# Scaling expert results by their choice's weight in the expert loop instead of in the final sums

## What was changed

Each dispatched row carries one more word, the weight of its choice (the DVE writes it beside the row, POOL waits for that). In the expert loop the DVE multiplies each tile of results by the weights that came with its rows, before the store. The final sums are plain additions: in the last half's four groups, the DVE does two additions of a whole group for three groups, POOL does both for the first one, and ACT has none. The output of POOL's group is stored second.

```diff
-ROW = D + 1
+ROW = D + 2
...
-        xgi = [x_[:, D:ROW].bitcast(i32) for x_ in xg]
+        xgi = [x_[:, D:D + 1].bitcast(i32) for x_ in xg]
+        xgp = [x_[:, D + 1:ROW] for x_ in xg]
...
@@ block.sync
-                for q in range(h * HQ, (h + 1) * HQ):
-                    sp.wait_ge(s_o, q + 1)
+                for q in (range(HQ), (HQ + 1, HQ) + tuple(range(HQ + 2, NT // SG)))[h]:
+                    if q == HQ:
+                        sp.wait_ge(s_ol, 2)
+                    else:
+                        sp.wait_ge(s_o, q + 1 - h)
                     sp.dma_start(out_t[q], xres[q]).then_inc(s_out, 16)
@@ block.scalar
-            for q in range(HQ, NT // SG):
-                act.wait_ge(s_yr[q], 16)
-                for b in range(SG):
-                    t = q * SG + b
-                    last = actv(yin[q][:, b, 1, :], yin[q][:, b, 1, :], ACT.Copy, scale=gk[:, t:t + 1, 1])
-                last.then_inc(s_o2, 1)
@@ block.gpsimd
                     pool.wait_ge(s_pd, (h + 1) * UNITS)
+                    pool.wait_ge(s_pw, h + 1)
...
             for i in range(10, MT):
                 store(i)
+            q = HQ
+            pool.wait_ge(s_yr[q], 16)
+            pool.wait_ge(s_xr, 16 * (NT // SG))
+            pool.sem_inc(s_turn, 1)
+            g.tensor_tensor(xres[q], xres[q], yin[q][:, :, 0, :], ALU.add).then_inc(s_ol, 1)
+            pool.wait_ge(s_ol, 1)
+            g.tensor_tensor(xres[q], xres[q], yin[q][:, :, 1, :], ALU.add).then_inc(s_ol, 1)
@@ block.vector
                     v.tensor_tensor(selb[:, :, :], sel1[:, :, :], sel2[:, :, :], ALU.add).then_inc(s_sel, 1)
+                    for j in range(UNITS):
+                        need(dve, s_disp[j], 64 * h)
+                    v.tensor_copy(pay[:, :, :, D + 1], gk[:, mine, :].rearrange("p t k -> p k t")).then_inc(s_pw, 1)
...
             def first_choice(t):
-                v.scalar_tensor_tensor(xres[q][:, b, :], yin[q][:, b, 0, :], gk[:, t:t + 1, 0], xres[q][:, b, :],
-                                       ALU.mult, ALU.add).then_inc(s_o1, 1)
+                v.tensor_tensor(xres[q][:, b, :], yin[q][:, b, 0, :], xres[q][:, b, :], ALU.add).then_inc(s_o1, 1)
             def second_choice(t):
-                one = v.scalar_tensor_tensor(xres[q][:, b, :], yin[q][:, b, 1, :], gk[:, t:t + 1, 1], xres[q][:, b, :],
-                                             ALU.mult, ALU.add)
+                one = v.tensor_tensor(xres[q][:, b, :], yin[q][:, b, 1, :], xres[q][:, b, :], ALU.add)
...
-                v.tensor_tensor(yb[ring(i)], PS[4 + i % 2][:, 0:D], b2s[:, bass.ds(e, 1), :].rearrange("p e f -> p (e f)"), ALU.add).then_inc(s_y, 1)
+                v.tensor_tensor(yb[ring(i)], PS[4 + i % 2][:, 0:D], b2s[:, bass.ds(e, 1), :].rearrange("p e f -> p (e f)"), ALU.add).then_inc(s_yu, 1)
+                dve.wait_ge(s_yu, i + 1)
+                v.tensor_scalar(yb[ring(i)], yb[ring(i)], xgp[ring(i)], None, ALU.mult).then_inc(s_y, 1)
                 between_tiles(i)
-            for q in range(HQ, NT // SG):
+            for q in range(HQ + 1, NT // SG):
                 dve.wait_ge(s_yr[q], 16)
-                for b in range(SG):
-                    first_choice(q * SG + b)
-                dve.wait_ge(s_o1, (q + 1) * SG)
-                dve.wait_ge(s_o2, q - HQ + 1)
+                v.tensor_tensor(xres[q], xres[q], yin[q][:, :, 0, :], ALU.add).then_inc(s_o2, 1)
+                dve.wait_ge(s_o2, q - HQ)
                 v.tensor_tensor(xres[q], xres[q], yin[q][:, :, 1, :], ALU.add).then_inc(s_o, 1)
```

More of the change, by code:

```diff
@@ L257, in build @@
         s_pd = sem("row_targets_written")
+        s_pw = sem("row_weights_written")
         s_turn = sem("pool_turns")
@@ L274, in build @@
         s_dn = sem("down_product")
+        s_yu = sem("result_unweighted")
         s_y = sem("result_ready")
@@ L278, in build @@
         s_o1 = sem("first_choice_added")
-        s_o2 = sem("second_choice_scaled")
+        s_o2 = sem("group_first_added")
+        s_ol = sem("pool_group_steps")
         s_o = sem("output_ready")
@@ L841, in row_targets @@
                 pool.sem_inc(s_turn, 1)
-                g.tensor_copy(pay[:, :, (f % UNITS) * UG:(f % UNITS + 1) * UG, D:ROW].bitcast(i32).rearrange("p k b o -> p k (b o)"),
+                g.tensor_copy(pay[:, :, (f % UNITS) * UG:(f % UNITS + 1) * UG, D:D + 1].bitcast(i32).rearrange("p k b o -> p k (b o)"),
                               dest[:, f * UG:(f + 1) * UG, :].rearrange("p b k -> p k b")).then_inc(s_pd, 1)
```

## The computation

```python
logits = x_flat @ gate_w.T
probs = jax.nn.softmax(logits / TEMPERATURE, axis=-1)
topk_probs, topk_idx = jax.lax.top_k(probs, TOPK)          # TOPK = 2
hidden = jax.nn.relu(jnp.einsum('th,ehf->tef', x_flat, w1) + b1[None])
all_out = jnp.einsum('tef,efh->teh', hidden, w2) + b2[None]
gathered = jnp.take_along_axis(all_out, topk_idx[:, :, None], axis=1)
y_flat = jnp.sum(gathered * topk_probs[:, :, None], axis=1)
...
x = x + _L0_ffn_ref(_L0_cond_ref(...), ...)
```

## Baseline

| | before |
|---|---|
| time, median of 3 runs (lowest to highest) | 536.5 us (534.88 to 537.53) |
| profiled execution: its time / its span | 537.76 us / 535.9 us |
| mean granted TensorE clock | 0.953 |
| PE busy | 466.2 us (87%) |
| DVE busy | 360.3 us (67%) |
| ACT busy | 308.8 us (58%) |
| POOL busy | 231.6 us (43%) |
| chain that ended last | PE 71%, issue 6%, DMA 6%, POOL 5%, DVE 5% |

### One profiled run, no edit

How to read it: one execution, slowest core, us unless ns; L and a number is a source line. 1 busy time by engine, 2 the same in 40 slices (tenths; PEclk the granted TensorE clock), 3 DMA queues, 4 the chain that set the end, 5 groups by cost and what they waited for, 6 DMA issues and landing times.

```text
span 535.9 us, 12931 instructions
## 1 busy us (share of the span) xinstructions
PE 466.2 (87%) x3268; PEld 397.8 (74%) x3300; DVE 360.3 (67%) x1070; ACT 308.8 (58%) x1120; POOL 231.6 (43%) x553
## 2 busy tenths in 40 slices
PE   4567889999999999899999998798999399999960
PEld 4355767777777888677777776587999299999960
DVE  4257899999997899999999977154643033334635
ACT  1003557677675666567667665565666166666633
POOL 0222222222322223322366766433577777775450
PEclk9957999999999999999999999999999699999985
DMA  8930000000211110000110000163341233551217
GB/s 253 353 130 20 2 1 1 1 0 20 61 35 27 38 42 21 2 1 1 26 36 22 31 31 29 48 192 98 91 101 52 68 97 91 178 159 48 69 57 235
DMA packets 36449, 37.05 MB, mean 69 GB/s; under 512 B 5519, under 2 KB 32309, under 8 KB 36000
## 3 DMA queue, kind: packets, MB, share of 16 engines
q1 hardware_dynamic: 31232, 22.97, 15.5%
q0 software_dynamic: 4864, 9.12, 4.8%
q10 hardware_dynamic: 288, 4.19, 1.9%
HBM read 25.74 MB, written 12.62 MB: 72 GB/s over the span
## 4 chain that ended last, share of the span: by engine, by line
PE 71%; issue 6%; DMA 6%; POOL 5%; DVE 5%; SPq 4%; ACT 2%; POOLq 0%; DVEq 0%; ACTq 0%
PE ps L476 65%; POOL expert_inputs L851 3%; PE ps L565 2%; DMA rcb<-rcb_d 2%; PE ps L671 1%; SPq L458 1%; DMA wx<-expert_inputs 1%; PE ps L547 1%; ACT w1s L712 1%; SPq L440 1%; DMA expert_rows<-eqn,wx 1%; POOL loc L835 1%; DMA ad<-adj 1%; DMA w1s<-expert_rows 1%; SPq L441 1%
## 5 line engine op out<-in xcount | busy, mean ns | idle before, releaser
L712 ACT ACTIVATE eqn<-ps,b1s 128x128 f32<-128x128 f32 x312 | 89.4, 369 | 53.2 <-PE ps L476 53.2
L1151 DVE TENSOR_REDUCE sc<-ps 128x128 f32<-128x512 f32 x128 | 87.1, 681 | 9.7 <-PE ps L476 3.4
L476 PE MATMUL ps<-xt,eqn 128*128 128x128 f32 x624 | 85.4, 281 | 1.6 <-DVE eqn L1232 0.9
L476 PE MATMUL ps<-w2s,eqn 128*128 x624 | 84.3, 279 | 1.1 <-ACT eqn L712 0.7
L476 PEld LDWEIGHTS ps<-xt,eqn 128*128 128x128 f32 x624 | 76.4, 193 | 3.2 <-ACT xt L712 1.5
L476 PEld LDWEIGHTS ps<-w2s,eqn 128*128 128x128 f32 x624 | 76.7, 194 | 2.6 <-issue 2.1
L851 POOL DMA_INDIRECT expert_inputs<-pay,posi x64 | 64.4, 1006 | 25.8 <-issue 21.0
L864 POOL CAST parts<-vac 128x16 bf16<-128x16 f32 x64 | 12.7, 199 | 140.8 <-DVE vac L1169 140.8
L904 POOL DMA_INDIRECT expert_rows<-eqn,wx x54 | 53.1, 984 | 42.5 <-DVE eqn L1288 33.0
L476 PE MATMUL ps<-wx,xc 128*128 128x136 f32 x256 | 53.2, 290 | 19.3 <-POOL wx L836 16.5
L712 ACT ACTIVATE pr<-pr,nm 128x128 f32<-128x128 f32 x128 | 50.2, 394 | 19.7 <-DVE nm L1161 19.4
(11 more groups left out here) (156 smaller groups left out, 914.4 us busy)
## 6 DMA issues: line engine op xcount, KB each, us to landing
wx<-expert_inputs SPq DMA_DIRECT2D x54, 64.5 KB, 1.9
xs<-xT SPq DMA_DIRECT2D x16, 128.0 KB, 2.7
mk<-mask SPq DMA_DIRECT2D x16, 128.0 KB, 3.6
ad<-adj SPq DMA_DIRECT2D x16, 128.0 KB, 2.9
w1s<-w ACTq DMA_DIRECT2D x1, 2048.0 KB, 11.3
w2s<-w ACTq DMA_DIRECT2D x1, 2048.0 KB, 16.6
pay<-expert_rows SPq DMA_DIRECT2D x4, 512.0 KB, 6.4
w1s<-expert_rows SPq DMA_DIRECT2D x4, 512.0 KB, 5.0
```

Source lines behind the costliest of these rows:

```text
L476: return nc.tensor.matmul(o, l, r, start=start, stop=stop, **k)
L712: return nc.scalar.activation(o, i, f, **k)
L1151: v.tensor_reduce(sc[v_ % 2][:, b, :], ps_s[b][:, :].rearrange("p (r j) -> p j r", r=TYPES), AX.X, ALU.max).then_inc(s_sm, 1)
```

## Measured

Slower: a run takes 0.58% more time than it did.

| | before | after |
|---|---|---|
| time, median of 7 runs each (lowest to highest) | 535.48 us (534.88 to 537.53) | 539.96 us (538.67 to 540.53) |
| ratio to before, 95% interval | | 1.0058 (1.0038 to 1.0078) |
| profiled execution: its time / its span | 537.76 / 535.9 us | 540.18 / 538.3 us |
| mean granted TensorE clock | 0.953 | 0.960 |

What follows compares the result with a forecast made beforehand. TensorE was taken to pace the expert loop, followed by one chain of last stores, loads and sums. Sum: 536.5 - 2.1 + 0.8 + 0.35 = 535.55, so 535.5 us; range 533.4 to 537.7 us.

Steps and rivals of the forecast that it cites:

- I expect it to fit: Final sums: POOL has until 531.1 us for its group, 2.5 us per addition after the first landing.
- The sums: End of kernel: last group lands at 529.6, two plain additions of 0.69 us end at 531.1, 2.1 us saved.
- The loop: Mid-loop: scaling and a small copy of weights delay the second half's dispatch, for which TensorE waits, by about 0.8 us.
- The slack of 0.43 us: Summing tiles: 0.43 us free between weight copy and its matmuls, so a scaling of 0.3 to 0.35 us fits.
- The last store: End of the expert loop: the last tile's store comes 0.35 us later.
- The strongest way to slower: Loop scaling of 0.6 us passes the slack in 17 summing tiles, about 539.5 us; slower by over 0.5% given 0.12.

## Afterwards

### Why the prediction was wrong

The prediction was 535.5 us, almost no change, with a range up to 537.7. Measured was 539.96 us, slower by 0.58% (0.38 to 0.78%).

**The main cause: POOL closes the program.** The prediction let the end come 2.1 us earlier because the last sum would be made earlier, and gave POOL until that time for its group: "I expect it to fit". The additions did fit: POOL's second one ended at 530.17 us, before the last sum of the DVE at 533.37. What failed is the step from there to the end, at which the prediction put nothing for POOL. Each engine leaves the program with a DRAIN, an instruction that the views of busy time leave out. POOL's is over 7.92 to 7.94 us after POOL's last instruction, in all six kernels that were profiled. Before the change that instruction was the last store, and the DRAIN was over at 528.6, unseen under the sums. With the additions it is over at 538.1, 2.1 us after SyncE had seen the last output land and gone through its own (536.0), and the program ends with it: from the last sum to the end it is 4.97 us instead of 2.73, a loss of 2.24 us. A fill of 0.10 us on POOL, put late into the kernel before with nobody waiting for it, made it slower to 1.0081 (1.0056 to 1.0106); the same fill 5.8 us earlier gave 1.0010 (0.9984 to 1.0037). With POOL's group given back to the DVE, the changed kernel took 1.0013 (0.9988 to 1.0037) of the time before. So without the one group that was put on POOL, no loss clear of the noise is left: what the scaling costs, the cheaper sums about pay back.

**The sums gained 0.96 us, not 2.1.** The number rested on two additions of 0.69 us that start when the last group lands. Two things stood against it. The first group, which lands first, went to POOL, so the DVE started only with the second, at 528.36, 5.1 us after the first load's issue. And additions of the two engines that met took longer: one of the DVE took 1.63 us instead of 0.69, POOL's second one 1.71 instead of 1.26. The Trainium skill, page "SBUF — State Buffer", section "Who interferes with whom", says that a DVE instruction with two inputs from SBUF contends with a GpSimd (here POOL) instruction that reads SBUF, and calls this an exclusive lock. The trace agrees: the DVE's addition at 528.36, already under way when POOL's second began, kept its 0.69 us, POOL's ended 1.12 us after it, and the DVE's next one 0.55 us after POOL's. No run here looked at what the two engines share. The 0.94 us that this one addition lost are most of the missing 1.1. Alone with all four groups the DVE finished 9.05 us after the first load's issue, 1.1 us sooner than with POOL's help and 2.05 us sooner than in the kernel before, which is the gain that had been forecast. There its last group landed about 6.1 us after its issue at 526.1, so near 532.2, and its first addition started at 532.46: the chain of additions and the landing came out almost together.

**The loop.** The prediction took 0.8 us for it, because TensorE stands still in mid-loop until the second half's rows are dispatched, and the scaling, with the small copy that puts the choices' weights beside the rows, would make that later. It took nothing for the rest. The path was right, the size was not. Counted from the loop's first tile, the first of these dispatches starts 1.46 us later than before (at 380.26 us, before at 379.89), and TensorE goes on 1.20 us later (at 426.57, before at 426.46). Only 0.75 us of this are left at the 33rd tile, and that this agrees with the forecast is luck: the granted clock, down to 0.50 (1.2 GHz) when TensorE restarts after standing still for 9.18 us before and 7.67 after, was still 0.50 between 430.0 and 430.6 us before but 1.00 (2.4 GHz) after, and eight matmuls on the way took 1.56 us instead of 1.91, the transpose behind them 0.27 instead of 0.42. By the last tile the loop is 1.65 us behind. The slack of 0.43 us between the DVE's copy of an expert's first weights and the matmuls that need it was read in the last 17 tiles, where the first half's results are summed, and it holds there; it was not there everywhere. TensorE's waits for that copy grew from 0.9 us in 2 places to 3.1 us in 7. Six of the seven lie before the standstill, which takes up 1.5 of the 2.7 us that the loop is behind by then. The seventh, 0.50 us at 470.85, stays: the copy had started after 0.87 us of idle time, and why it started late was not followed. The rest are smaller steps in both directions, 0.2 us or so each, not followed either. Without the scaling the same loop took 1.33 us less, and was 0.37 us longer than before the change. So the loop's term is 1.65 us instead of 0.8, of which the scaling made 1.33.

**The last store** came 0.56 us later, not 0.35: the last tile's scaling took 0.53 us, where an ordinary one takes 0.29.

**The strongest way to slower** that was named, a scaling of 0.6 us that outruns the slack in each of 17 summing tiles, did not come about: the scaling took about 0.3 us there, and from the 62nd tile to the last the loop lost nothing against the kernel before (0.58 us behind at the one, 0.56 at the other, by the clocks of the two profiles). Its 539.5 us agreed with the measurement for another reason.

Put together from the loop's start on, the two traces give +1.65 us in the loop, +0.56 for the last store, -0.96 in the sums and +2.24 from the last sum to the end, +3.5 us in all; the prediction had 0.8, 0.35, -2.1 and nothing. The stretch before the loop, which the change hardly touches, took from 350.5 to 353.3 us up to the first tile's result in the six profiled executions, so single spans are compared only behind it, and the verdicts are taken from the ratios.

### What to carry to other kernels

Ask of every engine not only when its last work ends, but when it can leave the program: here POOL needed 7.9 us more after its last instruction, and this was free only as long as it had nothing to do near the end. An engine's idle time at the end is then not free room for work. And before splitting a short chain of additions between POOL and the DVE, price the pair together, not each alone; here one engine with all the work was faster than two.

### What the runs showed of the hardware

- POOL's closing DRAIN ended 7.92 us (once 7.94) after its last instruction, whether that was an indirect store, an addition or a fill of 128 by 1. The DVE's, at 0.73 us, is over about 0.05 us after its last addition, ACT's and TensorE's took 0.8 to 1.3 us. What POOL does in that time was not looked into; all kernels here issue indirect DMAs from POOL, and whether it is as long without them was not tried.
- One addition of two 128x512 tiles takes 0.69 us on the DVE and 1.26 us on POOL when it does not have to wait for the other engine's; one that began while the other engine's was under way took 1.63 us on the DVE and 1.71 us on POOL.
- After TensorE had stood still for 9.18 us the granted clock was 0.50 for about 4.2 us more, after 7.67 us for about 3.3 us, and full again from there on; the matmuls in between took up to about twice as long (2.07 us against 1.06 for eight of one kind), in one execution of each kernel.
- The views of busy time and the chain of waits do not show the DRAIN: the chain after ended with the last sum at 533.4, 5.0 us before the span's end. A gap between the last line of the timeline and the span is a reason to look at the closing instructions of each engine.
